# Causal attention: the mask products on TensorE give way to zeros that GpSimd writes into the probabilities

## The chip, the core and the metric

One core of a Trainium2 chip runs the whole program as one launch. The metric is device microseconds, the median of three runs. The engines' short names in the profile are PE (TensorE), DVE (VectorE), ACT (ScalarE), POOL (GpSimd) and SP (SyncE, which issues the transfers).

## What is computed

An input of 4096 tokens with 256 features goes through half a feed-forward block (which holds two layers of window attention with MLPs), a causal attention over all 4096 tokens, and the same half block again. The change lies in the causal attention alone: 16 heads of 16 dimensions.

```python
q = rope(proj(wq, bq))
k = rope(proj(wk, bk))
v = proj(wv, bv)
score = jnp.einsum('bhqd,bhkd->bhqk', q, k) / math.sqrt(HEAD_DIM)
causal = jnp.tril(jnp.ones((S, S), dtype=bool))
score = jnp.where(causal[None, None], score, -jnp.inf)
attn = jax.nn.softmax(score, axis=-1)
out = jnp.einsum('bhqk,bhkd->bhqd', attn, v)
```

## The kernel before

The causal stage (`causal_attention`) works on eight pairs of heads, one after the other; the first six are turns of a loop of two pairs each, the last two are written out. The 4096 queries of a pair are cut into 8 **groups** `g` of 512 queries, and each group meets keys in blocks `j` of 128 up to its own end: 4, 8, ... 32 blocks. One such block of keys against one group is a **unit** (144 in a pair), and two units in a row are a **duo** (72). In the last four units of a group, its **diagonal units** (here called a, b, c, d), the block of keys lies among the group's own queries: columns of queries before the block are left out (`first_column`), so that a to d are 512, 384, 256 and 128 columns wide, and in the first 128 of these columns the keys above the diagonal have to be masked. Units 0 and 1 of a pair are both 512 wide, so that unit 1 has 256 columns to mask.

For each unit and both heads, PE makes the transposed scores in PSUM (`scores`, L1164: keys in the partitions, queries in the columns, the row maximum already subtracted by two extra rows of the operands). ACT takes their exponential into one of six buffers of SBUF (`exponentials`, L1233, tile `d_probs`). PE multiplies these probabilities with the values (`sum_values`, L1188) into sums for the group, which are transposed at the group's end (L1152).

Masking before: in a diagonal unit PE adds a matrix of 0 and -1e30 to the scores by two more products (L1169, the identity `identb` times `cmask`), one per head, before ACT may read them.

The row maxima that are subtracted come from a second stream. PE makes scores the other way round (L1133, queries in the partitions), a **chunk** of up to 512 keys for 128 queries and both heads at a time, in three PSUM banks in turn, and DVE reduces each head's chunk to a maximum (L1271; L1267 where the chunk crosses the diagonal). These chunks run 48 units ahead of the units. When a group's maxima are complete, DVE joins them (L1276), GpSimd splits them into two parts (`split_maxima`, L1314 and L1316), PE transposes these (L1147) and SP's transfers write them into the rows of the operand.

PE's order is written out by hand: in `body`, for each of the two halves `j` of a duo, one chunk of the other stream, the scores of the unit two places ahead, and half of a duo's value products; then the remaining items of the duo (a transposition of maxima or of sums). So unit d's scores stand right before the first value products of the duo that holds a and b:

```python
for duo in range(NDUO):
    for j in range(2):
        # ... a chunk
        scores(p, b, 2 * duo + 2 + j)
        if j == 1:
            sum_values(p, b, duo, 0)
        elif duo > 0:
            sum_values(p, b, duo - 1, 1)
    # ... maxima or sums to transpose
```

GpSimd, before, copies the next pair's values (L1327) and splits maxima, and is otherwise idle in this stage. `pass_gate` (L59) is a wait on a semaphore with a step of another one behind it.

Of the kernel before, what the change touches and what calls it, by code (L numbers as in the profile page):

```python
# [9 lines left out]
BF16 = mybir.dt.bfloat16  # L10
# [4 lines left out]
P = 128  # L15
# [43 lines left out]
def pass_gate(eng, sem, semaphore, value):  # L59

    eng.wait_ge(semaphore, value)
    eng.sem_inc(sem.gates_passed, 1)
# [907 lines left out]
UNITS = [(g, j) for g in range(NG) for j in range(GT * (g + 1))]  # L970
NU = len(UNITS)
NDUO = NU // 2
GROUP_END = {(g + 1) * (g + 2) - 1: g for g in range(NG)}

CHUNKS = [(t, c) for g in range(NG) for t in range(GT * g, GT * (g + 1)) for c in range(g + 1)]
# [79 lines left out]
def causal_attention(nc, m, sem):  # L1055

    with ExitStack() as ctx:
# [3 lines left out]
        def ps(name, shape, dt=F32):  # L1061
            return ctx.enter_context(nc.psum_tensor(name, shape, dt))

        names = """past_set s_made s_read st_made exp_made pv_done o_read v_cleared v_in neg_made max_high_made split_made maxT_copied
            max_row_in max_in""".split()
        (past_set, s_made, s_read, st_made, exp_made, pv_done, o_read, v_cleared, v_in, neg_made, max_high_made, split_made, maxT_copied,
         max_row_in, max_in) = (ctx.enter_context(nc.semaphore("d_" + n)) for n in names)

        q, k, stack_in = m.q, m.k, m.stack_in
# [23 lines left out]
        def rows(i, count):  # L1093
            return slice(i * HALF, i * HALF + count)
# [30 lines left out]
        def _(pe):  # L1125
# [29 lines left out]
            def scores(p, b, n):  # L1155

                g, j = UNITS[n]
                col = first_column(n)
                if j == 0:
                    pe.wait_ge(max_in, 32 * (NG * p + g) + 32)  # L1160
                pe.wait_ge(exp_made, FREE_ST + NU * p + n - 1)
                diagonal = j >= GT * g
                for head in range(2):
                    mm = nc.tensor.matmul(st[:, n % 2, head, col:GW], k[rows(head, MROWS), b, j * P:(j + 1) * P],  # L1164
                                          q[rows(head, MROWS), b, g * GW + col:(g + 1) * GW], start=True, stop=not diagonal)
                if diagonal:
                    blocks = 2 if n == 1 else 1
                    for head in range(2):
                        mm = nc.tensor.matmul(st[:, n % 2, head, col:col + blocks * P], m.identb[:],  # L1169
                                              m.cmask[:, 2 - blocks:2].rearrange("p a i -> p (a i)"), start=False, stop=True)  # L1170
                mm.then_inc(st_made, 1)

            def sum_values(p, b, duo, half):

                g, j0 = UNITS[2 * duo]
                if half == 0:
                    pe.wait_ge(exp_made, FREE_ST + NU * p + 2 * duo + 2)
                    if duo == 0:
                        pe.wait_ge(v_in, 2 * p + 2)
                    if j0 == 0:  # L1180
                        pe.wait_ge(o_read, FREE_O + NG * p + g)
                    if j0 == GT * g + 2:
                        return
                for c in range(4):
                    head, odd = c // 2, c % 2
                    n = 2 * duo + odd
                    cols = slice(max(first_column(n), half * GW // 2), (half + 1) * GW // 2)
                    mm = nc.tensor.matmul(o_ps[32 * c:32 * c + 32, cols], vh[:, b, head, j0 + odd], probs[:, n % PROBS, head, cols],  # L1188
                                          start=(j0 == 0 and half == 0), stop=(j0 == GT * g + 2 * half), skip_group_check=True)
                if half == 1:  # L1190
                    mm.then_inc(pv_done, 2)
# [109 lines left out]

        @block.gpsimd
        def _(pool):
            nc.gpsimd.memset(vh[:], 0.0).then_inc(v_cleared, 1)
            pool.wait_ge(v_cleared, 1)
            for head in range(2):
                nc.gpsimd.tensor_copy(vh[:, 0, head, :, 0:HD + 1], m.V[:, :, head]).then_inc(v_in, 1)

            def split_maxima(of, g):

                pass_gate(pool, sem, neg_made, NG * of + g + 1)
                if not (isinstance(of, int) and of == 0 and g == 0):
                    pass_gate(pool, sem, maxT_copied, NG * of + g)
                nc.gpsimd.tensor_copy(max_parts[:, :, 0], neg_max[:]).then_inc(max_high_made, 1)  # L1314
                pool.wait_ge(max_high_made, NG * of + g + 1)
                nc.gpsimd.tensor_tensor(max_parts[:, :, 1], neg_max[:], max_parts[:, :, 0].bitcast(F32), ALU.subtract).then_inc(split_made, 1)  # L1316

            for kind, g, _ in FIRST_ITEMS:
                if kind == "max":
                    split_maxima(0, g)  # L1320

            def body(p, b, turn, more):

                if more:
                    pass_gate(pool, sem, pv_done, FREE_PROBS + NU * p)
                    for head in range(2):
                        nc.gpsimd.tensor_copy(vh[:, 1 - b, head, :, 0:HD + 1], m.V[:, :, bass.ds(2 * p + 2 + head, 1)].rearrange("p t o d -> p (t o) d")).then_inc(v_in, 1)  # L1327
                for kind, g, ahead in PAIR_ITEMS if more else LAST_ITEMS:
                    if kind == "max":
                        split_maxima(p + 1 if ahead else p, g)  # L1330
            pairs(pool, body)


# [178 lines left out]
def build(nc, a, out):  # L1512

    with ExitStack() as ctx:
        m, made = Memory(), {}

        def sb(name, shape, dt=F32):
            return ctx.enter_context(nc.sbuf_tensor(name, shape, dt))
# [8 lines left out]
        m.X = tokens[:, 0:NT * D].rearrange("p (t d) -> p t d", d=D)  # L1527
        m.O = tokens[:].rearrange("p (t h d) -> p t h d", h=NH, d=HD + 1)
        m.ident = sb("ident", [P, P])
        m.identb = sb("identb", [P, P], BF16)  # L1530
        m.cmask = sb("cmask", [P, 3, P], BF16)
        m.masks = sb("masks", [P, 3, 2 * P])
        m.mask_first = m.masks[:, 2]
        m.zeros = sb("zeros", [1, P])
# [33 lines left out]
        with nc.Block() as block:  # L1568
            @block.sync
            def _(sp):  # L1570
                nc.sync.dma_start(m.ident[:], a["ident"]).then_inc(sem.consts_in, 16)
                nc.sync.dma_start(m.masks[:], a["masks"]).then_inc(sem.consts_in, 16)
                nc.sync.dma_start(m.identb[:], a["identb"]).then_inc(sem.consts_in, 16)
                nc.sync.dma_start(m.cmask[:], a["cmask"]).then_inc(sem.consts_in, 16)
                sp.wait_ge(sem.consts_in, 64)

            @block.gpsimd
            def _(pool):
                nc.gpsimd.memset(m.zeros[:], 0.0)
                nc.gpsimd.memset(m.minus_half[:], -0.5)  # L1580
# [43 lines left out]
    return np.ascontiguousarray(tables.reshape(NT, P, 2, 2, HD).astype(np.float32))  # L1624


def causal_masks():

    i, j = np.arange(P)[:, None], np.arange(P)[None, :]
    masks = np.stack([np.full((P, P), NEG), np.where(i > j, NEG, 0.0), np.where(j > i, NEG, 0.0)], 1)  # L1630
    return np.ascontiguousarray(masks.astype(mybir.dt.np(BF16)))


def arrays(i):

    f = lambda n: np.ascontiguousarray(i["L0_" + n])
    swap = lambda s: np.concatenate([s[:, WD // 2:], s[:, :WD // 2]], 1)
    qs, ks = f("ffn_q_scale"), f("ffn_k_scale")

    b1 = np.zeros((DEPTH, P, 2, NC), np.float32)  # L1640
    halves = f("ffn_b1").reshape(DEPTH, 2, HID)
    b1[:, :, :, :NC - 1] = halves[:, :, :FULL].reshape(DEPTH, 2, NC - 1, P).transpose(0, 3, 1, 2)
    b1[:, :TAIL, 0, NC - 1] = halves[:, 0, FULL:]
# [8 lines left out]
    return {  # L1652
        "x": f("attn_x").reshape(S, D),
        "wqkv": f("ffn_wqkv"), "wo": f("ffn_wo"), "scales": np.ascontiguousarray(np.stack([qs, swap(qs), ks, swap(ks)], 1)),
        "w1": np.ascontiguousarray(w1), "b1": b1, "w2": np.ascontiguousarray(w2), "ln": np.ascontiguousarray(ln.transpose(0, 3, 1, 2)),
        "cwqkv": np.ascontiguousarray(np.concatenate([f("attn_wq").T, f("attn_wk").T, f("attn_wv").T], 1)),
        "cbias": np.concatenate([f("attn_bq"), f("attn_bk"), f("attn_bv")]), "cwo": np.ascontiguousarray(f("attn_wo").T), "cbo": f("attn_bo"),
        "crope": causal_tables(), "cmask": causal_masks(), "identb": np.eye(P, dtype=mybir.dt.np(BF16)),
        "rope": window_tables(), "masks": window_masks(), "ident": np.eye(P, dtype=np.float32),
    }  # L1660

# [13 lines left out]
```

## Time and profile before

| what | value |
|---|---|
| median of three runs | 4815.47 us (4808.09 to 4825.40) |
| the profiled execution | 4827.11 us, its span 4825.3 us |
| mean granted TensorE clock | 0.944 |
| busy in the span | PE 89%, DVE 78%, ACT 56%, POOL 28% |

The causal stage lies between about 1668 and 3337 us of the span. Times in the rows are microseconds from the span's start unless they are marked ns; a line number such as L1169 is that of the program printed above. The granted clock (PEclk) is a share of 2.4 GHz: 1.00 is that level, 0.50 is 1.2 GHz. In a group's row, busy us and the mean ns of one instruction stand behind the count. In the timeline, neighbours of one line are merged, with their count behind the x, and a start is that of the first of them.

### The profile page before, as it was taken

The numbers are of one execution on the slowest core, as the hardware profiler recorded it, in microseconds if no ns is written. First come the engines' busy times: TensorE is split into PE (matmuls) and PEld (weight loads), VectorE is DVE, ScalarE is ACT, GpSimd is POOL, SyncE is SP. The second block draws the span as 40 slices with busy tenths as digits, with TensorE's granted clock in tenths as the row PEclk, the third lists the DMA queues.
The fourth block names the chain that finished last, engine by engine and source line by source line (L and its number), as shares of the span: only waits on it lengthen the run. The fifth ranks groups of instructions, "written<-read, shape, count | busy, mean of one in ns | idle before, by whom it ended". The sixth has DMA issues, their size and how long they took to land. (4 is left out here: it accounts for less than half of the span.)

```text
span 4825.3 us, 102322 instructions
## 1 busy us (share of the span) xinstructions
PE 4276.6 (89%) x32768; PEld 2827.3 (59%) x32768; DVE 3781.4 (78%) x9022; ACT 2700.6 (56%) x5206; POOL 1357.0 (28%) x1285
## 2 busy tenths in 40 slices
PE   5998898997987499989989999998799979899897
PEld 4887777886864133333333333333588868688676
DVE  6999558997658598969878798984799955799855
ACT  5666335665323166757656676766366633566632
POOL 5666006664025000000000000001566610566500
PEclk9999999999999599979999899999899999999999
DMA  2001100001016302020220202001100110000102
GB/s 78 20 20 33 36 19 22 20 20 50 21 55 176 55 3 29 2 29 2 28 26 5 28 2 28 2 2 35 57 20 20 36 35 15 25 20 20 43 27 78
DMA packets 178538, 149.61 MB, mean 31 GB/s; under 512 B 22320, under 2 KB 173456, under 8 KB 176528
## 3 DMA queue, kind: packets, MB, share of 16 engines
q1 hardware_dynamic: 136144, 120.78, 10.7%
q10 hardware_dynamic: 42112, 25.17, 1.8%
q8 instruction: 165, 2.70, 0.2%
q14 instruction: 117, 0.96, 0.1%
HBM read 82.45 MB, written 29.88 MB: 23 GB/s over the span
## 5 line engine op out<-in xcount | busy, mean ns | idle before, releaser
L1233 ACT ACTIVATE d_probs<-d_st 128x1024 f32<-128x1024 f32 (+3 forms) x1152 | 1089.3, 956 | 564.0 <-PE d_st L1169 278.8
L1271 DVE TENSOR_REDUCE d_chunk_max<-d_s 128x1 f32<-128x512 f32 x1792 | 1150.2, 686 | 159.8 <-PE d_s L1133 150.2
L1133 PE MATMUL d_s<-d_k,d_q 48*128 48x512 f32 (+3 forms) x2304 | 590.6, 509 | 162.1 <-DVE d_chunk_max L1271 62.8
L1188 PE MATMUL d_o<-d_probs,d_v 128*32 128x256 f32 (+1 forms) x8704 | 725.3, 400 | 4.6 <-ACT d_sums L1227 1.9
L1133 PEld LDWEIGHTS d_s<-d_k,d_q 48*128 48x128 f32 x2304 | 228.6, 194 | 670.0 <-DVE d_chunk_max L1271 458.4
L323 ACT ACTIVATE probs_s<-scores_s,lowest_s 128x256 f32<-128x256 f32 x1024 | 508.2, 499 | 147.1 <-DVE lowest_s L365 147.1
L383 DVE TENSOR_SCALAR probs_s<-probs_s,rsum_s 128x256 f32<-128x256 f32 x1024 | 528.2, 577 | 9.0
L1164 PE MATMUL d_st<-d_q,d_k 50*128 50x512 f32 (+3 forms) x2304 | 465.2, 399 | 0.4 <-ACT d_probs L1233 0.4
L1314 POOL CAST d_max_parts<-d_neg_max 128x8 fp32r<-128x8 f32 x64 | 12.2, 191 | 1595.8 <-DVE d_neg_max L1276 1545.2
L365 DVE CUSTOM_DVE_ANT_0 scores_s<-ring_s,masks 128x256 f32<-128x256 f32 x1024 | 363.4, 420 | 124.2 <-PE ring_s L247 124.2
L439 POOL TENSOR_TENSOR rnorm_s<-ssq_s,minus_half 128x16 f32<-128x16 f32 x128 | 374.7, 2927 | 10.7
L576 ACT ACTIVATE gate_s<-ag_ps_s,b 128x512 f32<-128x512 f32 x192 | 132.2, 689 | 428.0 <-PE ag_ps_s L523 428.0
L1188 PEld LDWEIGHTS d_o<-d_probs,d_v 128*32 128x32 f32 x8704 | 175.8, 110 | 333.4 <-issue 208.9
L233 PE MATMUL ring_s<-ident,probs_s 128*128 128x128 f32 x2048 | 274.0, 282 | 98.0 <-DVE tokens L397 87.1
L195 PE MATMUL qkv_ps_s<-wqkv_high_s,hT_high_s 128*128 128x512 f32 x768 | 323.0, 421 | 25.8 <-DVE hT_low_s L353 25.8
L434 POOL TENSOR_TENSOR qk_s<-turned_s,crossed_s 128x512 f32<-128x512 f32 x128 | 163.5, 1277 | 620.5 <-DVE crossed_s L403 619.7
L523 PE MATMUL ag_ps_s<-mhT_high_s,w_high_s 128*128 128x512 f32 (+1 forms) x704 | 287.7, 409 | 43.9 <-DVE u_s L593 31.5
L317 ACT COPY probsT_s<-ring_s 128x512 f32<-128x512 f32 x512 | 264.6, 594 | 102.2 <-PE ring_s L233 102.1
L593 DVE SCALAR_TENSOR_TENSOR u_s<-ag_ps_s,b,gate_s 128x512 f32<-128x512 f32 x192 | 143.8, 749 | 221.0 <-ACT gate_s L576 219.1
L233 PEld LDWEIGHTS ring_s<-ident,probs_s 128*128 128x128 f32 x2048 | 225.4, 143 | 144.7 <-issue 85.4
L195 PE MATMUL qkv_ps_s<-wqkv_low_s,hT_high_s 128*128 128x512 f32 x768 | 307.7, 401 | 0.0
L195 PE MATMUL qkv_ps_s<-wqkv_high_s,hT_low_s 128*128 128x512 f32 x768 | 307.3, 400 | 0.0
(150 smaller groups left out, 8667.9 us busy)
## 6 DMA issues: line engine op xcount, KB each, us to landing
rope_raw_s<-in_rope_dram SPq DMA_DIRECT2D x128, 128.0 KB, 3.4
parts_dram<-c_partsT ACTq DMA_DIRECT2D x32, 512.0 KB, 3.5
d_q<-parts_dram SPq DMA_DIRECT2D x42, 256.0 KB, 11.4
d_k<-parts_dram SPq DMA_DIRECT2D x42, 256.0 KB, 16.1
h_s<-tokens SPq DMA_DIRECT2D x128, 64.0 KB
mlp_h_s<-tokens SPq DMA_DIRECT2D x32, 256.0 KB
h_s<-tokens SPq DMA_DIRECT2D x128, 63.5 KB
mlp_h_s<-tokens SPq DMA_DIRECT2D x32, 254.0 KB
```

The source lines that it names most:

```text
L195: mm = nc.tensor.matmul(qkv_ps[:, j], hT[high_or_low[0]][:, slot, c], w[high_or_low[1]][:, c, j * INNER:(j + 1) * INNER], start=(n == 0), ...
L233: mm = nc.tensor.transpose(ring[:, PT[n], (2 * i + b) * P:(2 * i + b + 1) * P], probs[:, 2 * n + i, b * P:(b + 1) * P], m.ident[:])
L323: nc.scalar.activation(probs[:, head], scores[:, head], ACT.Exp, bias=lowest[:, cur.slot, head:head + 1], scale=-1.0, accum_out=psum_row[: ...
L365: nc.vector.tensor_tensor_reduce(out=scores[:, head], in0=ring[:, SC[n // 2][i], n % 2 * 2 * P:(n % 2 + 1) * 2 * P], in1=mask, scale=1.0, ...
L383: nc.vector.tensor_scalar(probs[:, head], probs[:, head], rsum[:, cur.slot, head:head + 1], None, ALU.mult).then_inc(sem.probs_normal, 1)
L439: nc.gpsimd.tensor_tensor(rnorm[:, cur.slot], ssq[:, cur.slot], m.minus_half[:, 0:2 * WH], ALU.pow).then_inc(sem.rnorm_made, 1)
L523: mm = nc.tensor.matmul(ag_ps[0:rows, c % 2, half], w1[parts[0]][:, k, col:col + rows], hT_parts[parts[1]][:, k], start=(n == 0), stop=(n ...
L1133: nc.tensor.matmul(s_ps[:, (n + head) % BANKS, 0:w], q[rows(head, SROWS), b, t * P:(t + 1) * P], k[rows(head, SROWS), b, c * GW:c * GW + w ...
L1164: mm = nc.tensor.matmul(st[:, n % 2, head, col:GW], k[rows(head, MROWS), b, j * P:(j + 1) * P], q[rows(head, MROWS), b, g * GW + col:(g + ...
L1188: mm = nc.tensor.matmul(o_ps[32 * c:32 * c + 32, cols], vh[:, b, head, j0 + odd], probs[:, n % PROBS, head, cols], start=(j0 == 0 and half ...
L1233: nc.scalar.activation(probs[:, n % PROBS, :, col:GW], st[:, n % 2, :, col:GW], ACT.Exp).then_inc(exp_made, 1)
L1271: nc.vector.tensor_reduce(largest, s, AX.X, ALU.max).then_inc(s_read, 1)
```

## The change

The two mask products of a diagonal unit go, and with them their constants and the transfers of these. In their place GpSimd goes through the probabilities of each diagonal unit once ACT has written them, and puts 0 where the key's position is after the query's (`keep_past`, an affine select in place: 128 columns of two heads, 256 in unit 1). PE's value products of a duo that begins at or behind its group's diagonal wait for both of its selects (`past_kept`). GpSimd's body is written in the order of duos now: the selects of a duo, in duo 2 the copy of the next pair's values, then the splitting of maxima that belongs to this duo.

```diff
@@ causal_attention, block.tensor, scores
                 for head in range(2):
                     mm = nc.tensor.matmul(st[:, n % 2, head, col:GW], k[rows(head, MROWS), b, j * P:(j + 1) * P],
-                                          q[rows(head, MROWS), b, g * GW + col:(g + 1) * GW], start=True, stop=not diagonal)
-                if diagonal:
-                    blocks = 2 if n == 1 else 1
-                    for head in range(2):
-                        mm = nc.tensor.matmul(st[:, n % 2, head, col:col + blocks * P], m.identb[:],
-                                              m.cmask[:, 2 - blocks:2].rearrange("p a i -> p (a i)"), start=False, stop=True)
+                                          q[rows(head, MROWS), b, g * GW + col:(g + 1) * GW], start=True, stop=True)
                 mm.then_inc(st_made, 1)
@@ sum_values
                 if half == 0:
                     pe.wait_ge(exp_made, FREE_ST + NU * p + 2 * duo + 2)
+                    if j0 >= GT * g:
+                        pe.wait_ge(past_kept, NT * p + DIAGONAL.index(2 * duo) + 2)
@@ block.gpsimd
+            zero = pool.to_reg(0.0)
...
+            def keep_past(p, n):
+
+                col = first_column(n)
+                width = 2 * P if n == 1 else P
+                probs_n = probs[:, n % PROBS, :, col:col + width]
+                pass_gate(pool, sem, exp_made, FREE_ST + NU * p + n + 1)
+                nc.gpsimd.affine_select(probs_n, probs_n, [[0, 2], [1, width]], ALU.is_ge, zero, base=P - width, channel_multiplier=-1).then_inc(past_kept, 1)
...
             def body(p, b, turn, more):
 
-                if more:
-                    pass_gate(pool, sem, pv_done, FREE_PROBS + NU * p)
-                    for head in range(2):
-                        nc.gpsimd.tensor_copy(vh[:, 1 - b, head, :, 0:HD + 1], m.V[:, :, bass.ds(2 * p + 2 + head, 1)].rearrange("p t o d -> p (t o) d")).then_inc(v_in, 1)
-                for kind, g, ahead in PAIR_ITEMS if more else LAST_ITEMS:
-                    if kind == "max":
-                        split_maxima(p + 1 if ahead else p, g)
+                for duo in range(NDUO):
+                    for n in (2 * duo, 2 * duo + 1):
+                        if n in DIAGONAL:
+                            keep_past(p, n)
+                    if duo == 2 and more:
+                        next_values(p, b)
+                    for kind, g, ahead in ITEMS[duo]:
+                        if kind == "max" and (more or not ahead):
+                            split_maxima(p + 1 if ahead else p, g)
@@ the constants
-                nc.sync.dma_start(m.identb[:], a["identb"]).then_inc(sem.consts_in, 16)
-                nc.sync.dma_start(m.cmask[:], a["cmask"]).then_inc(sem.consts_in, 16)
-                sp.wait_ge(sem.consts_in, 64)
+                sp.wait_ge(sem.consts_in, 32)
```

On PE, at the end of a group before: the scores of unit d, its mask products, and the first value products of the duo that holds a and b. L1142 prepares the next chunk.

```order
L1161 REGISTER_ALU
L1164 MATMUL d_st<-d_q,d_k 128x128 [waits d_exp_made]
L1164 MATMUL d_st<-d_q,d_k 128x128
L1169 MATMUL d_st<-cmask,identb 128x128 x2
L1188 MATMUL d_o<-d_probs,d_v 32x256 [waits d_exp_made]
L1188 MATMUL d_o<-d_probs,d_v 32x128
```

The same place in the changed kernel (its line numbers differ by a few):

```order
L1162 REGISTER_ALU
L1164 MATMUL d_st<-d_q,d_k 128x128 [waits d_exp_made]
L1164 MATMUL d_st<-d_q,d_k 128x128
L1174 REGISTER_ALU [waits d_exp_made]
L1185 MATMUL d_o<-d_probs,d_v 32x256 [waits d_past_kept]
L1185 MATMUL d_o<-d_probs,d_v 32x128
```

The mask products are gone, and the value products wait for ACT and then for GpSimd.

On GpSimd, the beginning of a pair's body before: the copy of the next pair's values, then the first maxima.

```order
L1327 ISA [waits d_pv_done]
L1327 COPY d_v<-V 128x32x17
L1327 ISA
L1327 COPY d_v<-V 128x32x17
L61 ISA
L61 REGISTER_ALU [waits d_neg_made]
L1314 CAST d_max_parts<-d_neg_max 128x2x4 [waits d_maxT_copied]
```

The same in the changed kernel:

```order
L1322 AFFINE_SELECT d_probs<-d_probs 128x2x128 [waits d_exp_made]
L61 REGISTER_ALU
L1322 AFFINE_SELECT d_probs<-d_probs 128x2x256 [waits d_exp_made]
L61 REGISTER_ALU
L1322 AFFINE_SELECT d_probs<-d_probs 128x2x128 [waits d_exp_made]
L61 REGISTER_ALU
L1322 AFFINE_SELECT d_probs<-d_probs 128x2x128 [waits d_exp_made]
L1328 ISA [waits d_pv_done]
L1328 COPY d_v<-V 128x32x17
```

Group 0's four selects now stand ahead of the copy of the values, and group 1's four, which follow it, ahead of the first maxima.

## Rows read from the trace of the kernel before

**Rows 1.** Groups of instructions by form, PE: the mask products; busy us, mean ns | idle
```profile
L1169 PE MATMUL d_st<-cmask,identb 128*128 128x128 bf16 x496 | 74.7, 236 | 0.0
...
L1169 PE MATMUL d_st<-cmask,identb 128*128 128x256 bf16 x16 | 3.4, 294 | 0.0
```

**Rows 2.** Timeline without diagonal units: start us, us, engine, line, operation, count [idle before]
```profile
2381.41 6.42 DVE L1271 TENSOR_REDUCE d_chunk_max<-d_s 128x1 f32<-128x512 f32 x10 [0.30 <-PE d_s L1133]
...
2383.78 0.40 PE L1164 MATMUL d_st<-d_q,d_k 50*128 50x512 f32 x2
...
2384.23 1.02 ACT L1233 ACTIVATE d_probs<-d_st 128x1024 f32<-128x1024 f32 x1 [0.26 <-PE d_st L1164]
```

**Rows 3.** The same timeline, the diagonal units of group 4, fourth pair
```profile
2386.35 0.40 PE L1164 MATMUL d_st<-d_q,d_k 50*128 50x512 f32 x2
...
2386.68 0.28 PE L1169 MATMUL d_st<-cmask,identb 128*128 128x128 bf16 x2
...
2386.90 0.64 PE L1188 MATMUL d_o<-d_probs,d_v 128*32 128x256 f32 x8
...
2387.80 0.34 PE L1164 MATMUL d_st<-d_q,d_k 50*128 50x384 f32 x2
...
2388.39 0.81 ACT L1233 ACTIVATE d_probs<-d_st 128x768 f32<-128x768 f32 x1 [0.36 <-PE d_st L1169]
...
2390.84 0.63 PE L1188 MATMUL d_o<-d_probs,d_v 128*32 128x256 f32 x8
```

**Rows 4.** Windows, fourth pair, groups 2 to 7's diagonal: length, PE, PEld, DVE, ACT, POOL, PEclk
```profile
2337.89:2343.36 5.47, 5.47 (x58) 2.31 (x56) 5.29 (x9) 2.82 (x4) 0.00 (x0) 1.00 0.03 8
2359.22:2364.93 5.71, 5.57 (x58) 2.31 (x56) 5.27 (x12) 3.00 (x5) 0.39 (x2) 1.00 0.01 3
2386.35:2391.75 5.40, 5.40 (x59) 2.32 (x56) 4.90 (x11) 3.00 (x5) 0.00 (x0) 1.00 0.01 3
2419.00:2424.34 5.34, 5.34 (x59) 2.29 (x56) 4.64 (x11) 3.00 (x5) 0.00 (x0) 1.00 0.00 0
2457.16:2462.74 5.58, 5.44 (x59) 2.17 (x55) 4.95 (x11) 2.82 (x4) 0.39 (x2) 1.00 0.01 3
2500.94:2506.88 5.94, 5.62 (x61) 2.41 (x57) 4.85 (x12) 3.00 (x5) 0.00 (x0) 1.00 0.00 0
```

**Rows 5.** Low clock: one window (columns as above), then PE's timeline, mask products
```profile
2736.00:2771.00 35.00, 34.13 (x189) 12.70 (x185) 19.96 (x41) 15.27 (x18) 0.39 (x2) 0.50 0.59 69
...
1667.92 0.39 PE L1169 MATMUL d_st<-cmask,identb 128*128 128x128 bf16 x2
...
1890.14 0.40 PE L1169 MATMUL d_st<-cmask,identb 128*128 128x128 bf16 x2
...
1908.14 0.28 PE L1169 MATMUL d_st<-cmask,identb 128*128 128x128 bf16 x2
...
2743.24 0.40 PE L1169 MATMUL d_st<-cmask,identb 128*128 128x128 bf16 x2
2743.57 1.08 PE L1188 MATMUL d_o<-d_probs,d_v 128*32 128x256 f32 x8
...
2771.41 0.40 PE L1169 MATMUL d_st<-cmask,identb 128*128 128x128 bf16 x2
...
3169.51 0.40 PE L1169 MATMUL d_st<-cmask,identb 128*128 128x128 bf16 x2
```

**Rows 6.** POOL: two forms, mean ns after busy us; then a release by DVE, timeline
```profile
L419 POOL TENSOR_TENSOR rope_s<-rope_raw_s,scales 128x256 f32<-128x256 f32 x128 | 101.7, 794 | 30.8 <-DMA rope_raw_s<-in_rope_dram 30.8
...
L1327 POOL COPY d_v<-V 128x544 f32 x12 | 7.6, 669 | 53.0 <-PE d_o L1188 52.8 <-issue 0.2
...
2443.52 0.22 DVE L1276 TENSOR_REDUCE d_neg_max<-d_chunk_max 128x8 f32<-128x64 f32 x1
...
2444.00 0.19 POOL L1314 CAST d_max_parts<-d_neg_max 128x8 fp32r<-128x8 f32 x1 [43.01 <-DVE d_neg_max L1276]
```

**Rows 7.** Timeline at the program's start, SP's queue: the two transfers
```profile
1.66 0.43 SPq L1573 DMA_DIRECT2D identb<-in_identb_dram  x1
2.13 0.43 SPq L1574 DMA_DIRECT2D cmask<-in_cmask_dram  x1
```

More of the change, by code:

```diff
@@ L972 @@
 NDUO = NU // 2
+DIAGONAL = [n for n, (g, j) in enumerate(UNITS) if j >= GT * g]
 GROUP_END = {(g + 1) * (g + 2) - 1: g for g in range(NG)}
@@ L1062, in ps @@
             return ctx.enter_context(nc.psum_tensor(name, shape, dt))
-        names = """past_set s_made s_read st_made exp_made pv_done o_read v_cleared v_in neg_made max_high_made split_made maxT_copied
+        names = """past_set past_kept s_made s_read st_made exp_made pv_done o_read v_cleared v_in neg_made max_high_made split_made maxT_copied
             max_row_in max_in""".split()
-        (past_set, s_made, s_read, st_made, exp_made, pv_done, o_read, v_cleared, v_in, neg_made, max_high_made, split_made, maxT_copied,
+        (past_set, past_kept, s_made, s_read, st_made, exp_made, pv_done, o_read, v_cleared, v_in, neg_made, max_high_made, split_made, maxT_copied,
          max_row_in, max_in) = (ctx.enter_context(nc.semaphore("d_" + n)) for n in names)
@@ L1161, in scores @@
                 pe.wait_ge(exp_made, FREE_ST + NU * p + n - 1)
-                diagonal = j >= GT * g
                 for head in range(2):
                     mm = nc.tensor.matmul(st[:, n % 2, head, col:GW], k[rows(head, MROWS), b, j * P:(j + 1) * P],
-                                          q[rows(head, MROWS), b, g * GW + col:(g + 1) * GW], start=True, stop=not diagonal)
-                if diagonal:
-                    blocks = 2 if n == 1 else 1
-                    for head in range(2):
-                        mm = nc.tensor.matmul(st[:, n % 2, head, col:col + blocks * P], m.identb[:],
-                                              m.cmask[:, 2 - blocks:2].rearrange("p a i -> p (a i)"), start=False, stop=True)
+                                          q[rows(head, MROWS), b, g * GW + col:(g + 1) * GW], start=True, stop=True)
                 mm.then_inc(st_made, 1)
@@ L1316, in split_maxima, with next_values @@
                 nc.gpsimd.tensor_tensor(max_parts[:, :, 1], neg_max[:], max_parts[:, :, 0].bitcast(F32), ALU.subtract).then_inc(split_made, 1)
+            def keep_past(p, n):
[4 more added lines that the diff above has]
+                nc.gpsimd.affine_select(probs_n, probs_n, [[0, 2], [1, width]], ALU.is_ge, zero, base=P - width, channel_multiplier=-1).then_inc(past_kept, 1)
+            def next_values(p, b):
+                pass_gate(pool, sem, pv_done, FREE_PROBS + NU * p)
+                for head in range(2):
+                    nc.gpsimd.tensor_copy(vh[:, 1 - b, head, :, 0:HD + 1], m.V[:, :, bass.ds(2 * p + 2 + head, 1)].rearrange("p t o d -> p (t o) d")).then_inc(v_in, 1)
             for kind, g, _ in FIRST_ITEMS:
@@ L1529, in build @@
         m.ident = sb("ident", [P, P])
-        m.identb = sb("identb", [P, P], BF16)
-        m.cmask = sb("cmask", [P, 3, P], BF16)
         m.masks = sb("masks", [P, 3, 2 * P])
@@ L1624, in causal_tables @@
     return np.ascontiguousarray(tables.reshape(NT, P, 2, 2, HD).astype(np.float32))
[L1627 to L1631, printed above, removed]
 def arrays(i):
@@ L1657, in arrays @@
         "cbias": np.concatenate([f("attn_bq"), f("attn_bk"), f("attn_bv")]), "cwo": np.ascontiguousarray(f("attn_wo").T), "cbo": f("attn_bo"),
-        "crope": causal_tables(), "cmask": causal_masks(), "identb": np.eye(P, dtype=mybir.dt.np(BF16)),
+        "crope": causal_tables(),
         "rope": window_tables(), "masks": window_masks(), "ident": np.eye(P, dtype=np.float32),
```

## Prediction

> **What bounds the kernel now.** I read the forms of PE's groups first, to size what goes [rows 1]: 496 products of 128 columns at 236 ns and 16 of 256 columns at 294 ns, two for each of the 256 diagonal units (8 head pairs, 32 units each). Then the timeline of a stretch without diagonal units [rows 2]: DVE runs ten row maxima in 6.42 us with no gap, 0.642 us each. A unit of PE's schedule carries one chunk, which is two of them, so **DVE sets 1.284 us per unit** and PE keeps in step. ACT needs 1.02 us of that.
>
> Then the timeline of a diagonal group [rows 3]. From the unit's scores (2386.35) to the next unit's (2387.80) it takes 1.45 us, not 1.284: the mask product is issued at 2386.68 and the value product behind it at 2386.90, a **slot of 0.22 us** in PE's order, and here PE is the longer engine. How far DVE is idle in each diagonal group says how much of the slots can be given back [rows 4]: the rows are groups 2 to 7 of the fourth pair, each from its first diagonal scores to the next group's scores. DVE lacks only 0.18 us of 5.47 in group 2, then 0.44, 0.50, 0.70, 0.63 and 1.09 us.
>
> Last, the clock [rows 5]. After every pair's start the granted clock falls to the 1.2 GHz level and stays there for 10 to 40 us; in the stretch shown it is 0.50 with PE busy 34.13 of 35.00 us and DVE 19.96. There **PE alone is the bound**, and a mask's slot (2743.24 to 2743.57) is 0.33 us. 38 of the 256 diagonal units lie at this level, the first and the last being those shown.
>
> **The change, part by part.**
>
> *The mask products go.* At the low level 38 x 0.33 = 12.5 us, all on PE's path. In groups 2 to 7 at full clock (six groups in eight pairs) four slots are 4 x 0.22 = 0.88 us, but not more comes back than DVE has idle: 0.18 + 0.44 + 0.50 + 0.70 + 0.63 + 0.88 = 3.33 us per pair, 26.6 us over eight (the last pair has no chunks left in its groups 6 and 7, and there the whole slot is PE's). Not all idle time can be filled, since DVE runs three PSUM banks behind PE and a narrow chunk leaves it waiting however fast PE is. I take three quarters, 20 us; the bounds are 0 and the slots themselves, 48 x 0.88 = 42 us. The other 26 diagonal units stand in groups 0 and 1 at full clock, among waits for the sums and for the turn of the pair: 26 x 0.22 = 5.7 us at most, I take half, 3 us.
>
> *The selects come.* GpSimd gets 256 of them, on 2 x 128 elements a partition (2 x 256 for unit 1). No row shows this operation. The nearest [rows 6]: a sum of two 256-element inputs takes 794 ns, a copy of 544 elements 669 ns, a cast of 8 elements 0.19 us. One input, 256 elements, a comparison and a choice: I take **0.6 us**, between the half of the copy (0.33) and the doubled sum (1.6), nearest to the two rows themselves. The work is on an engine that is idle here. What counts is the chain that it puts between ScalarE's exponential and PE's value product.
>
> *PE's new wait.* The value products of a duo wait for both of its selects, and everything behind them on PE's queue waits too: the next chunk, which feeds DVE, and the next scores, which feed ScalarE. Its tightest place is the group's first duo, units a and b [rows 3]. From b's scores (2387.80) to the duo's first value product (2390.84) lie 3.04 us, which hold three mask slots (b's, c's, d's); without them 3.04 - 0.66 = 2.38 us. b's exponential starts 0.45 us after its scores where no mask is between (2383.78 to 2384.23) [rows 2] and takes 0.81 us [rows 3], so it ends at 1.26 us: **1.12 us are left for the select**. GpSimd starts 0.26 us after what releases it (DVE's end at 2443.74, start at 2444.00) [rows 6], and I allow 0.1 us for the way back to PE. So a select of up to 0.76 us is free, 0.6 us leaves 0.16 us over, and the row's 794 ns would just touch. If DVE, not PE, sets the pace, there is more: a unit then lasts 1.284 us. The second duo (c, d) is used a unit later and its exponentials are shorter. At the low clock PE is later and the slack larger. Cost: 0. At 1.0 us the wait would be 0.24 us in each of some 50 groups, 12 us.
>
> *Moves on GpSimd's queue.* The copy of the next pair's values now stands behind group 0's selects, some microseconds later; it is read a whole pair later. The splitting of a row maximum stands behind the selects of its duo. One of the eight (it belongs to group 3 of the next pair) shares a duo with diagonal units; there PE reaches the transposition only after the duo's value products, and the split's two operations (0.19 us and about as much again) lie beside these. Without that cover it would be some 0.5 us in seven pairs.
>
> *Ends.* Two constant transfers fewer are issued at the start, 0.43 us each [rows 7]: 0 to 0.9 us, I take 0.5. At the very end the last select is not covered: 0.26 + 0.6 + 0.1, about 1 us more, once.
>
> **Sum:** -12.5 - 20 - 3 - 0.5 + 1 = **-35 us**. The profiled execution took 4827.1 us, so it would take 4792; it lies 11.6 us above the median of the runs shown (4815.5), which would become **4780 us**, 0.7% less. A difference of 0.3%, 14 us, is about what can be told from none.
>
> One rule is weighed against this. Rows 6 show GpSimd at about 1.2 ns an element for a copy and 3.1 ns for a two-input sum, overhead included. The Trainium skill (GPSIMD Engine Reference, "Performance versus the Vector engine") puts loops with data-dependent branching at some 12 cycles an element against 1.8 for a tight loop; at its 1.2 GHz that would be, as an estimate, 2.6 us against 0.4 us for 256 elements. By the second the sum stands; by the first the change is slower, as in rival 1. No row here shows a select, so neither is borne out yet.
>
> **The rivals.**
>
> 1. *The select outlasts its slack* (slower). Place: the wait before the value products of units a and b. Above 1.1 us, the distance of two exponentials' ends, b's select also queues behind a's, and the wait grows by twice the excess: about 2s - 1.9 us for a select of s. A group gains 35/64 = 0.55 us, so it decides from s = 1.25 us on. At 1.5 us the wait is 1.1 us in 64 groups, 70 us, less the 35: 4850 us. For it: 0.76 us free is little, and the kind of operation has no row. Against it: the doubled width of a two-input sum would be needed. Chance 0.12. The page's rule on branching, named above, would put the kernel there or further.
>
> 2. *The clock comes back later* (same or slower). When it comes back in group 1's diagonal, group 2's first mask follows group 1's after 18.0 us (1890.14 to 1908.14); when it doesn't, after 28.2 us (2743.24 to 2771.41) [rows 5]. That is 10 us per pair. Six of eight pairs now get it back in group 1, during or right behind the mask products and the transposed sums that end the group; two only in group 2. If the masks help there and three pairs lose it, 30 us of the 35 go: 4810 us. If all six lose it, 4840 us. Against it: the mask has no fuller a slot than the products around it, and PE loses no busy share, since at this level it is the bound anyway. It could as well come back earlier: two pairs more in group 1 give 4760 us. By the Trainium skill (TensorE: Matmul & The Clock Gate, Part 1) activity releases the clock; the row with PE busy 34.13 of 35.00 us at 0.50 shows that a busy PE alone does not settle when. Chance of three or more pairs lost 0.12, of two gained 0.1.
>
> 3. *DVE keeps what PE gives* (no change). If DVE's idle time in the full-clock groups belongs to its own waits, only the 12.5 us of the low clock and little else come back: 4800 us. For it: group 2 shows DVE nearly full already. Chance 0.12.
>
> **How the numbers follow.** Forecast 0.54 (its own range 4765 to 4798), earlier clock 0.10, rival 3 0.12, rival 2 0.12 (a third of it slower), rival 1 0.12. Faster by over 0.3% (below 4801): the forecast, the earlier clock and a part of rival 3: 0.68. Same: the rest of rival 3 and most of rival 2: 0.17. Slower: rival 1 and the end of rival 2: 0.15. The range from 4752 to 4826 leaves out the slower cases and the tail of an earlier clock, some 0.18.
>
> **What would show it.** A select near 0.6 us, no idle time of PE put down to GpSimd in the diagonal groups, units there of 1.3 us or less from scores to scores, and a causal stage some 35 us shorter show the steps right. A wait of PE for the select of over 0.3 us per group shows the chain mis-sized; low-clock stretches that last into group 2 in more than two pairs, rival 2; diagonal groups at full clock that last as long as before with DVE idle as before, rival 3. A time above 4826 us makes the prediction wrong.

## The result, and the profile after

The changed kernel takes **4801.39 us** (median of 10 runs, 4788.76 to 4823.19), the kernel before on the same chip 4823.5 us (10 runs). The ratio is 0.9955, interval [0.9935, 0.9974]: **22 us less**, where the prediction had 35. The profiled execution took 4802.35 us.

The page of the changed kernel, its span and engines (busy us):

```profile
span 4800.5 us, 102109 instructions
PE 4236.0 (88%) x32256; PEld 2804.0 (58%) x32256; DVE 3781.4 (79%) x9022; ACT 2700.6 (56%) x5206; POOL 1461.3 (30%) x1541
```

The kernel before had PE at 4276.6 us and POOL at 1357.0. PE lost 41 us of work, POOL took up 104 in the shade of the others.

**The selects.** What the changed kernel's trace has on L1322 (durations in ns: shortest, median, longest), and who waited for it:

```profile
L1322 POOL TENSOR_SCALAR_AFFINE_SELECT d_probs<-d_probs x256: 408/408/622, 1673.0 to 3308.9; 128x256 f32<-128x256 f32 x128
...
who waited for it (us, times):
  PEld d_o L1185: 2.5, 13
```

One takes 0.41 us (0.62 for unit 1), and over the whole stage PE waited 2.5 us for all 256 of them.

**The diagonal units at full clock.** The changed kernel's timeline, group 4 of the fourth pair, as [rows 3]: units a to d, then the next group's first scores.

```profile
2382.59 0.40 PE L1164 MATMUL d_st<-d_q,d_k 50*128 50x512 f32 x2
2382.92 0.64 PE L1185 MATMUL d_o<-d_probs,d_v 128*32 128x256 f32 x8
...
2383.87 0.35 PE L1164 MATMUL d_st<-d_q,d_k 50*128 50x384 f32 x2
...
2384.23 0.41 POOL L1322 TENSOR_SCALAR_AFFINE_SELECT d_probs<-d_probs 128x256 f32<-128x256 f32 x1 [22.68 <-ACT d_probs L1230]
...
2385.23 0.41 POOL L1322 TENSOR_SCALAR_AFFINE_SELECT d_probs<-d_probs 128x256 f32<-128x256 f32 x1 [0.59 <-ACT d_probs L1230]
...
2386.56 0.63 PE L1185 MATMUL d_o<-d_probs,d_v 128*32 128x256 f32 x8
...
2387.69 0.40 PE L1164 MATMUL d_st<-d_q,d_k 50*128 50x512 f32 x2
```

The value products follow the scores after 0.33 us, not 0.55; unit a now lasts 1.28 us (1.45 before). The second select, unit b's, ends at 2385.64, and the products that need it start at 2386.56: 0.92 us are left over. The windows that answer to [rows 4], fourth pair, groups 2 to 7 (the same columns):

```profile
2334.48:2339.73 5.25, 4.87 (x52) 1.87 (x48) 5.25 (x9) 2.82 (x4) 1.63 (x4) 1.00 0.02 5
2355.59:2361.15 5.56, 4.85 (x50) 1.86 (x48) 5.29 (x12) 3.00 (x5) 1.68 (x5) 1.00 0.02 3
2382.59:2387.69 5.10, 4.80 (x52) 1.87 (x48) 4.90 (x11) 3.01 (x5) 1.63 (x4) 1.00 0.00 0
2414.93:2419.84 4.91, 4.65 (x51) 1.87 (x48) 4.63 (x11) 3.00 (x5) 1.64 (x4) 1.00 0.00 0
2452.64:2458.05 5.41, 4.69 (x50) 1.71 (x47) 4.93 (x11) 2.82 (x4) 1.54 (x4) 1.00 0.01 3
2496.25:2501.69 5.44, 4.86 (x52) 1.96 (x49) 4.81 (x12) 3.01 (x5) 1.97 (x6) 1.00 0.02 3
```

The six together take 31.67 us where they took 33.44. DVE still has 1.86 us of idle time in them (3.54 before), and now PE has more (2.95): neither engine is full, each waits for the other in turn. The last of these windows shows both waits, 1.3 us apart:

```profile
2500.01 1.29 DVE L1268 TENSOR_REDUCE d_chunk_max<-d_s 128x1 f32<-128x512 f32 x2 [0.40 <-PE d_s L1134]
...
2501.35 0.50 PE L1134 MATMUL d_s<-d_k,d_q 48*128 48x512 f32 x2 [0.54 <-DVE d_chunk_max L1268]
```

Over all eight pairs, from scores to scores, these groups went from 265.1 to 249.9 us: **15.2 us**.

**The low clock.** The changed kernel's timeline of a diagonal unit at 1.2 GHz:

```profile
1686.62 0.52 PE L1164 MATMUL d_st<-d_q,d_k 50*128 50x384 f32 x2
1687.07 1.08 PE L1185 MATMUL d_o<-d_probs,d_v 128*32 128x256 f32 x8
```

The slot of 0.33 us ([rows 5], 2743.24 to 2743.57) is gone from between them.

**PE's pauses.** The prediction had not looked at the loop's turns. In the kernel before, PE's timeline shows one pause in each of the two later turns; "issue" in the bracket means that PE waited for nothing that the profile records:

```profile
2094.60 0.80 PE L1133 MATMUL d_s<-d_k,d_q 48*128 48x512 f32 x2 [13.64 <-issue]
...
2527.38 0.79 PE L1133 MATMUL d_s<-d_k,d_q 48*128 48x512 f32 x2 [16.39 <-issue]
```

In the changed kernel there are two in each turn, and new ones in group 2 of the second, fourth and sixth pair (the first is shown; 2.12 us at 2325.06 and 0.92 at 2746.97 are the others):

```profile
1908.19 0.79 PE L1164 MATMUL d_st<-d_q,d_k 50*128 50x512 f32 x2 [2.62 <-issue]
...
2090.65 0.79 PE L1134 MATMUL d_s<-d_k,d_q 48*128 48x512 f32 x2 [3.29 <-issue]
...
2099.89 0.58 PE L1134 MATMUL d_s<-d_k,d_q 48*128 48x256 f32 x2 [8.24 <-issue]
...
2508.68 0.80 PE L1134 MATMUL d_s<-d_k,d_q 48*128 48x512 f32 x2 [3.40 <-issue]
...
2515.72 0.58 PE L1134 MATMUL d_s<-d_k,d_q 48*128 48x256 f32 x2 [6.03 <-issue]
```

That is 30.0 us before and 26.6 after. A second profile of the changed kernel (change_again below) has four pauses in the turns, 20.9 us, and none over 0.7 us in group 2: the short ones are not the same in every execution. A chunk's products of 512 columns take 0.79 or 0.80 us behind the pauses, not 0.50: the clock is at its low level there. In the second and the fourth pair a part of group 2 ran at the low clock, where all of it had been at the full one before. Yet both profiled executions have the same mean clock, 0.944, so that this pair of traces cannot show what the clock cost. So three things had to be told apart: the masks, the pauses and the clock.

### The profile page after: what moved, and what is told of

Read it like the earlier page. It is cut to its first block and busy times, and to the rows that moved or that the text cites. A ratio compares the mean times of both kernels' runs of the same rounds, so it can differ in the third digit from the quotient of the medians.

```text
span 4800.5 us, 102109 instructions
## 1 busy us (share of the span) xinstructions
PE 4236.0 (88%) x32256; PEld 2804.0 (58%) x32256; DVE 3781.4 (79%) x9022; ACT 2700.6 (56%) x5206; POOL 1461.3 (30%) x1541
## 3 DMA queue, kind: packets, MB, share of 16 engines
q8 instruction: 160, 2.62, 0.2%
## 5 line engine op out<-in xcount | busy, mean ns | idle before, releaser
L1322 POOL TENSOR_SCALAR_AFFINE_SELECT d_probs<-d_probs 128x256 f32<-128x256 f32 (+1 forms) x256 | 106.3, 415 | 1087.4 <-ACT d_probs L1230 1087.0
```

## The experiments

All were timed in 5 rounds against the kernel before. Ratios are to that kernel in the same call; "clock" is the mean granted clock over a kernel's runs. Over all 321 runs of the study, a run of the same kernel whose clock is lower by 0.001 takes 3.6 us more, and the times scatter by 3.4 us around that line; times "at an equal clock" are reckoned with that to 0.943. They are means, and for the kernel before, taken over all its 129 runs beside the experiments, this gives 4834 us, for the changed one 4801.

**One half of the change at a time.** Masks stay in groups 0 and 1, selects in groups 2 to 7 (late groups), and the other way round (early groups; `n >= 12` there):

```diff
+SELECTED = [n for n in DIAGONAL if n >= 12]
+MASKED = [n for n in DIAGONAL if n < 12]
...
-                        if n in DIAGONAL:
+                        if n in SELECTED:
                             keep_past(p, n)
```

> Selects in groups 2 to 7, mask products kept in groups 0 and 1, where the clock is low. Theory A (the loss is the clock: without masks in the first groups it comes back later or falls again in group 2): the diagonal groups 2 to 7 are 15 us shorter, as in the changed kernel's trace, and nothing is given back in group 2: 15 to 18 us below the kernel before, with group 2's other units as long as before. Theory B (the loss is a pause of PE for its code at one place of the loop): also 15 us shorter, but a pause of 1 to 3 us somewhere in group 1 or 2 wherever the shorter code puts it, 10 us below. Theory C (the early groups gain is real and nothing is given back on average): 15 us below, and the changed kernel clearly lower than this one.

> Selects in groups 0 and 1 alone, mask products kept in groups 2 to 7. Theory A: groups 0 and 1 some 15 us shorter, but 10 to 17 us given back in group 2 by the low clock: 0 to 7 us below the kernel before. Theory B: as A, but by a pause of PE that stands in the trace. Theory C: 15 us or more below.

Late groups: 4807.18 us, ratio 0.9964 [0.9937, 0.9991]. Early groups: 4807.17 us, 0.9959 [0.994, 0.9977]. At an equal clock they give 18 and 19 us, together a little more than the whole (33). The gain at full clock stays with groups 2 to 7: 249.4 us there in late groups, 266.9 in early groups. Early groups gain what theory C said, not the 0 to 7 us of theory A, and neither half has a lower clock: 0.9454 and 0.9455, with 0.9449 in the kernel before beside them.

**No masking at all, three selects, the change again, both.** In `neither`, `SELECTED` and `MASKED` are empty, so that it leaves the masking out; in `both` each holds all diagonal units; `change_again` is the changed kernel as it stands; `select_x2` and `select_x3` do each select two and three times, each waiting for the one before:

```diff
-                nc.gpsimd.affine_select(...).then_inc(past_kept, 1)
+                for again in range(3):
+                    if again > 0:
+                        pass_gate(pool, sem, select_made, (NSEL * p + SELECTED.index(n)) * 2 + again)
+                    sel = nc.gpsimd.affine_select(...)
+                    sel.then_inc(select_made if again < 2 else past_kept, 1)
```

> No mask products and no selects: the keys above the diagonal are not masked at all in the causal attention. If the select chain is covered (as the 2.5 us of PE waiting for it in the changed kernel's trace say), the time is that of the changed kernel within 5 us. If the selects cost something that the waits do not show (a port, queue order), it is 10 us or more below the changed kernel.

> Mask products kept and the selects added, so that the zeros are written twice over: the cost of the selects and of PE's new wait alone. If they are covered (one select 0.41 us against 0.76 us of slack), the time is that of the kernel before within 3 us at equal clock. If queue order or a port costs something, 5 us or more above.

> The changed kernel once more, beside the kernel before on the same chip. At an equal mean granted clock the first runs put it 32 us below the kernel before (its two halves 17.7 and 16.9 us), but its mean clock was 0.9428 against 0.9449, worth 8 us. Theory A (the change costs clock): again 0.942 to 0.943, 22 to 25 us below. Theory D (the clock difference was chance, ten runs on another chip): 0.944 to 0.945, 30 to 34 us below.

> Each select done twice, with a semaphore between: 0.41 + 0.1 + 0.41, about 0.92 us against 0.76 us of slack by the prediction's account: 0.16 us in some 50 groups, 8 us over the changed kernel at equal clock. If DVE sets the pace in these groups: 0 to 2 us. Three in a row cost 30 us at equal clock.

> Each select done three times in a row, with a semaphore between: 3 x 0.41 + 2 x 0.1, about 1.4 us. By the prediction's account of the slack (0.76 us free, twice the excess above 1.1 us) PE waits 0.9 us in each diagonal group at full clock, 50 of them: 45 us over the changed kernel, which is 20 us over the kernel before. If DVE sets the pace there, not PE, the slack is larger: 15 to 25 us over the changed kernel.

| kernel | median us | ratio | clock | at equal clock |
|---|---|---|---|---|
| neither | 4796.87 | 0.9931 [0.9909, 0.9952] | 0.9441 | 4800 |
| change_again | 4802.92 | 0.9941 [0.992, 0.9962] | 0.9429 | 4799 |
| select_x2 | 4793.41 | 0.9936 [0.9915, 0.9958] | 0.9443 | 4803 |
| select_x3 | 4847.69 | 1.0043 [1.0022, 1.0065] | 0.9391 | 4832 |
| both | 4826.54 | 0.9989 [0.9968, 1.0009] | 0.9460 | 4835 |

Without any masking the kernel is where the changed one is (4801 at an equal clock), and masks and selects together are where the kernel before is (4834). **The selects and PE's wait for them cost nothing; the products that go are the gain.** Two selects in a row (0.41 us, a gap of 0.16, 0.41) are still covered: PE's products waited 2.7 us for them in all, four times. With three, 1.55 us, PE waits, as the page of select_x3 shows (idle time of PE before the value products, and the releaser):

```profile
L1193 PE MATMUL d_o<-d_probs,d_v 128*32 128x256 f32 (+1 forms) x8704 | 733.4, 404 | 41.9 <-POOL d_probs L1333 36.1
```

The prediction had the wait begin at 0.76 us; it begins above 0.98. It had the kernel become slower than the one before from 1.25 us on; at 0.98 us the kernel is still faster, at 1.55 it is slower by its time (1.0043) but level with it at an equal clock (4832 against 4834). The price reckoned was too high: 1.2 us in 64 groups would be 77 us, the row has 36, and at an equal clock the kernel lost 31 against the changed one.

**The place of PE's code.** The pauses were the next suspect. Semaphore increments on PE ahead of the stage's loop move all of the loop's code by as many instructions, and do nothing else:

```diff
+PAD = 48
...
+            for _ in range(PAD):
+                pe.sem_inc(sem.gates_passed, 1)
             pe.sem_inc(pv_done, FREE_PROBS)
             for which in FIRST_ITEMS:
```

> The changed kernel with 48 semaphore steps more on PE's queue ahead of the stage's loop; nothing else. Theory B (the pauses of PE in group 2 of the second pair of each turn, 2.6, 2.1 and 0.9 us, come where the code has to be fetched, and their place is set by its position): the pauses stand at another place of the loop or are gone, and the time moves by up to 10 us either way. If they belong to the program's place (a wait, a transfer): they stand where they stood, and the time is that of the changed kernel within 4 us.

> The kernel before with 48 semaphore increments on PE ahead of the causal stage's loop; its mask products stay. Theory A (the pauses of PE at the loop's turns hang on where PE's code lies, not on the masks): the two pauses of 13.6 and 16.4 us change their length or place, and the time moves by as much, down to 15 us below the kernel before; the full-clock diagonal groups stay at 265 us over groups 2 to 7. Theory B (the shorter pauses of the changed kernel come from the missing products, and the 20 us that the padded changed kernel gained came from something else): pauses of 13 to 17 us as in the kernel before, and a time within 4 us of it at an equal mean clock.

> As before_pad48, with 144 increments. Theory A: pauses again of another length, no steady trend from 0 over 48 to 144 increments, time within 15 us either way of the kernel before. Theory B: pauses and time as in the kernel before, plus the increments themselves, a few us.

> The changed kernel with 24 increments in place of 48. Theory A: pauses at the turns between those of the changed kernel (11.5 and 9.4 us) and none, at other places; the time between 4775 and 4805 us where the kernel before takes 4827, and the full-clock diagonal groups stay at 250 us. Theory B: as the changed kernel, 4798 to 4806 us, pauses of 9 to 12 us at each turn.

> The changed kernel with 96 increments. Theory A: as for 24, without a steady trend in the number of increments: a time between 4775 and 4805 us, with the pauses and the stretches of low clock that set it. Theory B: as the changed kernel, 4798 to 4808 us.

> The kernel before with 24 increments. Theory A (the pauses at the loop's turns hang on the place of PE's code, and the masks are worth 25 to 35 us beside that): two to four pauses, 7 to 30 us together, and a time that follows them, 4800 to 4830 us; over the five placements the mean of the changed kernel lies 25 to 35 us under the mean of the kernel before. Theory B (the masks are worth little, the placement most): over the five placements the means lie less than 15 us apart. Clock: if the missing masks lower it, the mean granted clock of the kernel before stays at 0.945 to 0.947 in most placements and that of the changed kernel at 0.943 to 0.945; if placement does, the two overlap.

> As before_pad24, with 96 increments: Theory A 4800 to 4830 us by its pauses. Theory B: as the changed kernel at the same count (4791 us) within 15 us.

> The changed kernel with 144 increments, where the kernel before took 4820.6. Theory A: 4780 to 4802 us, by its pauses. Theory B: 4805 us or more, within 15 us of the kernel before at this count.

Each row has one count of increments; "pauses" are those of the profiled execution over 1 us, added up; "groups 2 to 7" are their diagonal units in all pairs there; the clock of the kernel before at 0 is that of its 129 runs beside the experiments.

| increments | before: us, clock, pauses, groups 2 to 7 | changed: us, clock, pauses, groups 2 to 7 | less |
|---|---|---|---|
| 0 | 4823.50, 0.9448, 30.0, 265.1 | 4801.39, 0.9428, 25.7, 249.9 | 22.1 |
| 24 | 4799.66, 0.9480, 8.5, 265.9 | 4784.75, 0.9452, 6.9, 249.6 | 14.9 |
| 48 | 4805.65, 0.9475, 7.5, 265.7 | 4779.29, 0.9458, 7.2, 249.4 | 26.4 |
| 96 | 4817.98, 0.9455, 6.8, 265.3 | 4791.04, 0.9440, 6.6, 249.9 | 26.9 |
| 144 | 4820.59, 0.9457, 14.1, 273.0 | 4792.97, 0.9436, 7.3, 249.7 | 27.6 |

The ratios run from 0.9946 to 0.9993 for the padded kernels before, and from 0.9907 [0.9878, 0.9935] (48) to 0.9943 [0.9917, 0.997] (144) for the padded changed ones. 48 increments alone, with all masks in place, are worth what the change is (0.9952 [0.9931, 0.9972]). The place of the code moves either kernel by up to some 20 us, but not in step with the pauses of the one execution that was profiled: at 96 increments the kernel before has 6.8 us of them instead of 30.0 and gains 5.5 us. Averaged over five places **the change is worth 23.6 us** (the five differences have a standard error of 2.4), close to what the single pair of kernels had shown and just under the 25 to 35 of theory A. The two padded kernels of a row ran in different calls; by their ratios to the kernel before in the same call the five differences are 17 to 34 us, 23 on average. At an equal clock the five are 33, 30, 31, 33 and 32 us. And in all five rows the changed kernel has the lower clock, by 0.0015 to 0.0028, 0.0020 on average. So it is unlikely that the place of the code alone lowered it. But the ranges of the two columns overlap, and two other kernels without mask products hardly differ from the kernel before beside them: neither (0.9441 against 0.9449) and select_x2 (0.9443 against 0.9442). How much of the 0.0020 belongs to the missing products is not settled.

**What the pauses wait for.** They lie where SP's twelve transfers of the next pair's operands run. In the kernel before these were issued from 2080.48 to 2088.3; the pause that ended at 2094.60 had begun at 2080.96. And the DMA view of it from 2090 to 2093 (packets, MB, share of 16 engines) has a queue for instructions beside the data's:

```profile
q1 hardware_dynamic: 42, 0.34, 87.5%
q8 instruction: 1, 0.02, 3.7%
```

So the transfers were moved, with PE's code where it was: behind the pair's first maximum (late load, in both kernels), or in three lots of four behind the first three maxima (spread load, in the changed one):

```diff
-                if more:
-                    sp.wait_ge(exp_made, FREE_ST + NU * p)
-                    load_heads(nc, m, p + 1, 1 - b, slice(0, S))
+                written = 0
                 for kind, g, ahead in PAIR_ITEMS if more else LAST_ITEMS:
                     if kind == "max":
                         max_rows(p + 1 if ahead else p, 1 - b if ahead else b, g)
+                        written += 1
+                        if more and written == 1:
+                            sp.wait_ge(exp_made, FREE_ST + NU * p)
+                            load_heads(nc, m, p + 1, 1 - b, slice(0, S))
```

> The kernel before, its masks and PE's code unchanged; SP issues the twelve transfers of the next pair's operands behind the first maximum of the pair instead of at its start, some 35 us later. Theory A (PE's code is fetched over the same DMA engines and waits behind these transfers): the pauses of 13.6 and 16.4 us at the turns shrink to 4 us or less each, and the time falls by 15 to 25 us, to 4800 to 4810 where the kernel before takes 4825. Theory B (the place of the code alone decides): pauses of 13 to 17 us as before, time within 4 us at an equal clock.

> The same in the changed kernel. Theory A: the pauses of 11.5 and 9.4 us at the turns shrink to 4 us or less each, those of group 2 (2.6, 2.1 and 0.9 us) go or turn up elsewhere behind the moved transfers; 4775 to 4788 us where the changed kernel takes 4801. Theory B: pauses and time as in the changed kernel, 4797 to 4806 us.

> The changed kernel with the twelve transfers in three lots of four, behind the first three maxima of the pair. Theory A: as late_load, and no pause over 1.5 us away from the turns either, since no lot fills the engines for more than 10 us: 4770 to 4785 us. Theory B: 4797 to 4806 us. A wait of PE for the operands themselves would show the last lot too late and add up to 10 us a pair.

Late load: **4840.6 us** in the changed kernel (ratio 1.0012 [0.999, 1.0034]), 4859.23 us in the kernel before (1.0078 [1.0049, 1.0107]). The times forecast were missed by some 50 to 65 us, but the pauses did what theory A says: they followed the transfers. (The changed kernel is again ahead, by 18.6 us, and by 33 at an equal clock.) PE's timeline of late load in the first pair, where no pause had been, with the transfers issued from 1703.80 to 1711.1:

```profile
1730.43 0.63 PE L1187 MATMUL d_o<-d_probs,d_v 128*32 128x256 f32 x6
1733.14 0.58 PE L1187 MATMUL d_o<-d_probs,d_v 128*32 128x128 f32 x2 [2.07 <-issue]
1733.65 0.79 PE L1136 MATMUL d_s<-d_k,d_q 48*128 48x512 f32 x2
```

and its DMA view from 1725 to 1730, then from 1730 to 1732:

```profile
q1 hardware_dynamic: 73, 0.54, 85.6%
...
q8 instruction: 1, 0.02, 5.7%
q1 hardware_dynamic: 9, 0.00, 0.8%
```

The packet of code comes only when the data have drained, and PE goes on 3 us later. The pauses add up to 26.1 us in ten places, about as much as in the changed kernel; but the clock fell again behind each of the six that lie away from the turns, and the granted clock from 1668 to 3337 us is 0.90 instead of 0.93, some 100 us more at 1.2 GHz. Its mean clock is 0.9357, 0.0071 under the changed kernel's, which at 3.6 us is 26 of the 33 us between their means. In the kernel before it is the same: 30.4 us of pauses in eight places under late load, 30.0 in two without, and a mean clock of 0.9365, not 0.9448.

Spread load: **4780.68 us, ratio 0.9893 [0.9868, 0.9919]**, 48 us under the kernel before and 21 under the changed one, as theory A had it (4770 to 4785). It was not run on the kernel before. PE's timeline shows what pauses are left, one in each later turn:

```profile
2079.29 0.79 PE L1141 MATMUL d_s<-d_k,d_q 48*128 48x512 f32 x2 [3.17 <-issue]
...
2492.33 0.79 PE L1141 MATMUL d_s<-d_k,d_q 48*128 48x512 f32 x2 [3.25 <-issue]
```

From 2075.5 to 2079.5 and from 2489 to 2492.3 the DMA engines carried packets of the instruction queues alone, 4 and 3 of them. The same holds for the turns of late load, which cost 5.8 us each in the changed kernel (3.25 and 2.56 in the first) and 6.4 to 6.5 in the kernel before. So 3.2 to 6.5 us is the price of the turn itself; the rest of the 9 to 16 us goes with the transfers, as code that waits behind data. (That queue q8 carries PE's code is inferred from its packets at the pauses.)

The Trainium skill (Runtime: NRT & Kernel Launch, "Instruction fetch mechanics") says that a sequencer fetches its code in blocks of 16 KiB over a DMA queue of its own, and that a taken branch out of the blocks at hand stops the engine until the target is there. The trace agrees: the page of the changed kernel counts 160 packets and 2.62 MB on q8, 16 KB each, and the pauses at the turns remain with the engines free of data.

```profile
q8 instruction: 160, 2.62, 0.2%
```

By the same section the cost of streaming code is mostly hidden; in late load it was not where a packet was due while the twelve transfers ran.

## Why the prediction was off, step by step

- **The select and PE's new wait** (0.6 us, cost 0): right in its cost, though the select was put at 0.6 us and takes 0.41, and the slack was put too small: 0.92 us are left over, and a second select still fits. Rival 1 is out for the change as it stands; select_x3 shows it where its condition is met, at half the price reckoned. By the Trainium skill (GPSIMD Engine Reference, "Performance versus the Vector engine") a tight loop would be, as an estimate, 0.38 us for 256 elements and a branching one 2.6 us; the row has 0.41, the tight loop. For unit 1's 512 elements that estimate would be 0.77 us; the row has 0.62, less than it, and the row decides.
- **Groups 2 to 7 at full clock** (three quarters of DVE's idle time, 20 us): this step failed in size. Four places give 15.2 to 16.3 us, 15.8 on average (144 increments are left out: in that profile of the kernel before a pause of 3.5 us fell into these units, and the clock was at 0.50 for 72 us behind it). The share is 0.6, not 0.75: with the slot gone, PE waits for DVE's banks in the same units in which DVE still waits for PE.
- **Low clock, groups 0 and 1, start and end** (-12.5, -3, -0.5, +1, together -15 us): at an equal clock the change gives 31.7 us on average over the five places, 15.8 of them in groups 2 to 7. The 16 us that are left agree with this sum, a share of the shorter pauses (3 us at 0 increments) among them. Early groups, the change in groups 0 and 1 alone, give 19. The single terms were not measured apart, though the slot of 0.33 us is gone from the rows.
- **The clock** (costed at 0, with rival 2 as the exception): this is the step that failed most. The changed kernel runs at a mean clock lower by 0.0020, 7 us by the slope of 3.6 us. Rival 2 was right in sign, not in size (it had 10 us for each pair that loses its clock); in the profiled execution the clock also fell again in group 2, which it had not named. Why it is lower on average stays open, and so does whether the missing products do it: the two profiled executions have the same clock, and the low-clock time of single profiles scatters by more than the 19 us (0.0020 of 4800, at half speed) that would have to be found.
- **The pauses at the turns**: not in the prediction at all. In the one pair of kernels that it compared their sum differs by only 3 us; but with the transfers in three lots, which leaves 6.4 us of pauses, the changed kernel is 21 us faster.
- **Rival 3**: out. Diagonal groups at full clock became shorter in all eight pairs.

So the two terms that failed are groups 2 to 7, 15.8 us where 20 were forecast, and the clock, 7 us lost where nothing was forecast. With both, the sum of 35 becomes 24, which is what the five places show; the first is read from the traces, the second rests on the slope, and its cause is open.

## What to carry to other kernels

Read every wait that the profile puts down to nothing ("issue") before costing a change to a loop: an edit shifts the code, and the code's fetch may fall behind a bulk transfer or not, which here weighed about as much as the edit. Keep bulk transfers away from a loop's turn and in lots that drain soon, and time a small change at several places of its code. Where two engines take turns, do not count on all of the idle time that the one seems to offer when the other gets faster; here 0.6 of it came back.

## What the runs showed of the hardware

- An affine select on GpSimd over 128 partitions took 408 ns for 256 elements and 622 ns for 512, with 0.16 us from the end of one to the start of the next that waited for it.
- PE paused for 1 to 16 us beside twelve transfers of 256 KB, and the pauses moved with the transfers: a packet of 16 KB on the queue for instructions came when the data had drained. At a turn of the loop with no data on the DMA engines the pauses were 3.2 to 6.5 us.
- Many short pauses went with a longer time than a few long ones: with 26.1 us in ten places the kernel took some 33 us more than with 25.7 us in six, and 26 of these go with its lower clock; a stretch at 1.2 GHz followed each pause.
